# A graph network's second diffusion step: where a tile's logits, neighbour sums and mixed sums stand in the engines' order

## The diff under test

In the second step only, TensorE and ScalarE get another order, `half_ahead`. While the masked row of tile j is transposed and multiplied, the logits of the tile that VectorE takes up in the next half are made and copied, two chunks at a time in three places: behind the transposes and `turn`, behind the first half of `attend` and `mix`, and behind the second half of `attend`. The neighbour sums come last in the half and are those of the tile whose masked row is next. ScalarE's two first sums of a tile are split, and the copies of chunks stand ahead of the second sums, between the second and the first, and between the two first ones. On VectorE `finish` (the addition of the mixed sum to H) moves from ahead of the sorting to behind it. The first step keeps its order.

```diff
--- before.py
+++ after.py
@@ -1407,7 +1407,20 @@
                         (2, lambda p, q: attend(p, j, 0)), (mixed, lambda p, q: mix(p, 1 - j)),
                         (2, lambda p, q: attend(p, j, 1))]
 
-            in_order(pe, [*half(0, 3), *half(1, 2)], T // 2)
+            def half_ahead(j):
+
+
+                following, lag = 1 - j, 1 - j
+                chunks = [(lag, lambda p, q, n=n: logits(p, q, following, n)) for n in range(NL)]
+                rows = [(3 - j, lambda p, q, n=n: neighbours(p, following, n)) for n in range(3)]
+                return [(3, lambda p, q: all_transposes(p, j)), (4 - j, lambda p, q: turn(p, following)),
+                        *chunks[0:2], (3, lambda p, q: attend(p, j, 0)), (4 - j, lambda p, q: mix(p, following)),
+                        *chunks[2:4], (3, lambda p, q: attend(p, j, 1)), *chunks[4:], *rows]
+
+            if evals == 1:
+                in_order(pe, [*half(0, 3), *half(1, 2)], T // 2)
+            else:
+                in_order(pe, [*half_ahead(0), *half_ahead(1)], T // 2)
 
         @block.scalar
         def _(act):
@@ -1444,9 +1457,10 @@
                 act.wait_ge(mass_ready, t + 1)
                 act.activation(at(mass, q, j), at(mass, q, j), ACT.Exp, scale=-1.0).then_inc(exp_done, 1)
 
-            def sums(p, q, j, r, S):
+            def sums(p, q, j, r, S, which=(0, 1)):
                 t = p * 2 + j
-                for i, (func, a) in enumerate(((ACT.Relu, under), (ACT.Sign, signs))):
+                for i in which:
+                    func, a = ((ACT.Relu, under), (ACT.Sign, signs))[i]
                     n = 2 * r + i
                     if not (isinstance(t, int) and t == 0 and n == 0):
                         act.wait_ge(summed, t * 2 * evals + n)
@@ -1454,16 +1468,24 @@
                     act.activation(junk[:].bitcast(F8), rows_of(p, q, j)[:, 0:N], func, bias=S[q][:, j:j + 1], scale=-1.0,
                                    saturate=False, accum_out=at(a, q, j)).then_inc(summed, 1)
 
-            def first_sums(p, q, j):
+            def first_relu(p, q, j):
                 t = p * 2 + j
                 act.wait_ge(guessed, t * 2 + 1)
                 act.activation(first[q][:, j:j + 1], at(chance, q, j), ACT.Exp).then_inc(begun, 1)
                 act.wait_ge(begun, t * 2 + 1)
                 core.fence(act)
-                sums(p, q, j, 0, first)
+                sums(p, q, j, 0, first, (0,))
+
+            def first_sign(p, q, j):
+                t = p * 2 + j
+                sums(p, q, j, 0, first, (1,))
                 act.wait_ge(guessed, t * 2 + 2)
                 act.activation(at(bell, q, j), at(bell, q, j), ACT.Exp,
                                scale=0.5 / QUANTILE ** 2).then_inc(begun, 1)
+
+            def first_sums(p, q, j):
+                first_relu(p, q, j)
+                first_sign(p, q, j)
 
             def second_sums(p, q, j):
                 t = p * 2 + j
@@ -1489,18 +1511,27 @@
                 for n in range(NL):
                     evacuate(p, q, j, n)
 
-            products_0, products_1 = (2, lambda p, q: products(p, 0)), (3, lambda p, q: products(p, 1))
-            turned_0, turned_1 = ((2, lambda p, q, j=j: rows_turned(p, j)) for j in range(2))
-            logits_0, logits_1 = ((0, lambda p, q, j=j: all_evacuated(p, q, j)) for j in range(2))
-            exponentials_0, exponentials_1 = ((0, lambda p, q, j=j: exponentials(p, q, j)) for j in range(2))
-            first_0, first_1 = ((0, lambda p, q, j=j: first_sums(p, q, j)) for j in range(2))
-            second_0, second_1 = (0, lambda p, q: second_sums(p, q, 0)), (1, lambda p, q: second_sums(p, q, 1))
+            def half_ahead(j):
+
+
+
+                following, lag = 1 - j, 1 - j
+                chunks = [(lag, lambda p, q, n=n: evacuate(p, q, following, n)) for n in range(NL)]
+                return [(3, lambda p, q: rows_turned(p, j)), (4 - j, lambda p, q: products(p, following)),
+                        (1, lambda p, q: exponentials(p, q, j)), *chunks[0:2],
+                        (2 - j, lambda p, q: second_sums(p, q, following)), *chunks[2:4],
+                        (1, lambda p, q: first_relu(p, q, j)), *chunks[4:], (1, lambda p, q: first_sign(p, q, j))]
+
             if evals == 1:
+                products_0, products_1 = (2, lambda p, q: products(p, 0)), (3, lambda p, q: products(p, 1))
+                turned_0, turned_1 = ((2, lambda p, q, j=j: rows_turned(p, j)) for j in range(2))
+                logits_0, logits_1 = ((0, lambda p, q, j=j: all_evacuated(p, q, j)) for j in range(2))
+                exponentials_0, exponentials_1 = ((0, lambda p, q, j=j: exponentials(p, q, j)) for j in range(2))
+                first_0, first_1 = ((0, lambda p, q, j=j: first_sums(p, q, j)) for j in range(2))
                 in_order(act, [logits_0, turned_0, products_1, exponentials_0, first_0,
                                 logits_1, turned_1, products_0, exponentials_1, first_1], T // 2)
             else:
-                in_order(act, [logits_0, turned_0, products_1, exponentials_0, second_1, first_0,
-                                logits_1, turned_1, products_0, exponentials_1, second_0, first_1], T // 2)
+                in_order(act, [*half_ahead(0), *half_ahead(1)], T // 2)
 
         @block.vector
         def _(dve):
@@ -1837,8 +1868,8 @@
                 in_order(dve, [take_1, below_0, largest_0, below_1, finish_1,
                                 take_0, sort, keep_0, largest_1, keep_1, finish_0, check], T // 2)
             else:
-                in_order(dve, [take_1, largest_0, below_0, finish_1, sort_0, keep_0,
-                                (2, statistics), take_0, largest_1, below_1, finish_0, sort_1, keep_1, check], T // 2)
+                in_order(dve, [take_1, largest_0, below_0, sort_0, finish_1, keep_0,
+                                (2, statistics), take_0, largest_1, below_1, sort_1, finish_0, keep_1, check], T // 2)
 
 
 def filters(core, X3, W1, parts_in, weights_loaded, b):
```

## What the kernel has to compute

```python
def _top_p_attention(X, W1, W2, W3):
    q = X @ W1.T @ W2.T
    k = X @ W3.T
    logits = q @ k.T / TAU
    probs = jax.nn.softmax(logits, axis=-1)
    idx = jnp.argsort(-probs, axis=-1)
    sp = jnp.take_along_axis(probs, idx, axis=-1)
    cs = jnp.cumsum(sp, axis=-1)
    keep_sorted = cs - sp < TOP_P
    rows = jnp.arange(probs.shape[0])[:, None]
    mask = jnp.zeros(probs.shape, dtype=bool).at[rows, idx].set(keep_sorted)
    A = probs * mask
    return A / jnp.maximum(A.sum(-1, keepdims=True), 1e-12)
...
R = S + jnp.eye(N, dtype=X.dtype)
R = R / R.sum(-1, keepdims=True)
for n in range(STEPS):
    A = _top_p_attention(Xa, W1, W2, W3)
    Xf = R @ Xf
    Xa = A @ Xa
    Z = Z + Xf @ U1[n].T + Xa @ U2[n].T
h = X + Z
```

## Where the time went without the edit

| what | value |
|---|---|
| median of three runs | 3041.66 us |
| the profiled execution, its time | 3042.38 us |
| the profiled execution, its span in the profile | 3040.7 us |
| TensorE busy with matmuls | 2323.6 us, 76% of the span |
| VectorE busy | 1941.9 us, 64% |
| ScalarE busy | 1232.8 us, 41% |
| GpSimd busy | 638.9 us, 21% |

### Profiler output for the unedited kernel

One profiled execution on the slowest core, in us unless ns is written; L12 is line 12 of the kernel. 1 busy time (PEld: TensorE's weight loads), 2 busy tenths in 40 slices (PEclk: granted clock), 3 DMA queues, 4 the chain that ended last, 5 costly groups with the idle time before them and its releaser, 6 DMA issues. The chain is left out here.

```text
span 3040.7 us, 44231 instructions
## 1 busy us (share of the span) xinstructions
PE 2323.6 (76%) x14310; PEld 1704.2 (56%) x14310; DVE 1941.9 (64%) x4668; ACT 1232.8 (41%) x1981; POOL 638.9 (21%) x1649
## 2 busy tenths in 40 slices
PE   4499999498728999869825873877555499999999
PEld 3377777286406778758504752766444244444468
DVE  5567777433247786784338788888873577777741
ACT  3466555212356666642366763766412100000000
POOL 2000000200134443430044542545302200000000
PEclk9699999799759999989857987999777699999999
DMA  1322221063100000000100000000004000000012
GB/s 45 117 96 95 95 95 57 13 205 112 41 17 13 27 19 23 18 22 18 43 17 6 16 15 6 16 11 15 10 10 152 1 1 0 0 0 0 0 49 94
DMA packets 49299, 120.85 MB, mean 40 GB/s; under 512 B 5952, under 2 KB 24672, under 8 KB 45792
## 3 DMA queue, kind: packets, MB, share of 16 engines
q1 hardware_dynamic: 49120, 118.83, 11.3%
HBM read 93.85 MB, written 24.97 MB: 39 GB/s over the span
## 5 line engine op out<-in xcount | busy, mean ns | idle before, releaser
L1892 DVE SCALAR_TENSOR_TENSOR fil_acc<-bank,fil_node,fil_acc 128x256 f32<-128x256 f32 x682 | 330.0, 484 | 110.0 <-PE bank L1960 97.4
L1346 PE MATMUL bank<-idf,X 128*128 128x128 f32 x968 | 138.6, 306 | 205.3 <-DVE step_recips L1810 205.3
L1423 ACT ACTIVATE step_PT<-bank 128x512 f32<-128x512 f32 (+1 forms) x264 | 128.1, 575 | 371.1 <-PE bank L1346 371.1
L1958 PE MATMUL bank<-parts_in,fil_xTh 128*128 128x512 f16 x704 | 268.4, 381 | 0.0
L1959 PE MATMUL bank<-parts_in,fil_xTh 128*128 128x512 f16 x704 | 268.3, 381 | 0.0
L1960 PE MATMUL bank<-parts_in,fil_xTl 128*128 128x512 f16 x704 | 268.1, 381 | 0.0
L1356 PE MATMUL bank<-kH,qHL 128*128 128x512 f16 (+1 forms) x264 | 105.9, 401 | 195.0 <-ACT step_E L1432 150.4
L1346 PEld LDWEIGHTS bank<-idf,X 128*128 128x128 f32 x968 | 122.3, 157 | 217.4 <-DVE step_recips L1810 208.6
L722 PE MATMUL bank<-V,HL 128*128 128x256 f32 x968 | 236.0, 386 | 0.2
L1378 PE MATMUL bank<-H,step_PT 128*128 128x256 f32 x968 | 216.0, 379 | 0.0
L1378 PE MATMUL bank<-A,step_PT 128*128 128x256 f32 x968 | 216.0, 379 | 0.0
(11 more groups left out here) (382 smaller groups left out, 5056.7 us busy)
## 6 DMA issues: line engine op xcount, KB each, us to landing
gat_A<-in_adj SPq DMA_DIRECT2D x22, 1408.0 KB, 5.9
step_a<-adjT SPq DMA_DIRECT2D x44, 352.0 KB, 2.9
gcn_raw<-in_L_W SPq DMA_DIRECT2D x16, 512.0 KB, 4.8
split<-gcn_halves SPq DMA_DIRECT2D x16, 512.0 KB, 3.4
parts_in<-split SPq DMA_DIRECT2D x4, 2048.0 KB, 19.3
adjT<-gat_a SPq DMA_DIRECT2D x22, 352.0 KB, 2.3
gcn_a<-adjT SPq DMA_DIRECT2D x22, 352.0 KB, 4.0
out_a<-adjT SPq DMA_DIRECT2D x22, 352.0 KB, 2.9
```

The costliest lines, as they stand in the source:

```text
L1346: last = pe.transpose(p_bank[n % nb][:, i * 128:i * 128 + 128], M[j][:, (b + i) * 128:(b + i) * 128 + 128], core.idf[:])
L1423: act.activation(PT[:, b * 128:(b + m) * 128], p_bank[n % len(p_bank)][:, 0:m * 128], ACT.Copy).then_inc(pT_done, 1)
L1892: c(dve.scalar_tensor_tensor(out=acc[k][:], in0=ps, scalar=node[k][:, n:n + 1], in1=acc[k][:], op0=ALU.mult, op1=ALU.add))
L1958: pe.matmul(w_bank[n % 4][:], xTh[k][:, x], wh[:, blk], start=c == 0, stop=False)
```

## On the chip

Faster: a run takes 1.6% less time than it did.

The kernel after takes 2991.62 us (median of four runs, 2988.41 to 2994.66) against 3041.81 us before (also four runs): 50.2 us less, ratio 0.9839 with a 95% interval from 0.9827 to 0.985. The forecast was 3016 us with a range from 3000 to 3035 us; the direction was right, the size half of what came.

The account below looks back on a forecast made before the run. VectorE was taken to set the second step's round, with only its waiting removable: 3041.7 us, less 32 us of waits (about 22 for logits, some 10 for the mixed sum), plus 6.5 us coming back, about 3016 us, range 3000 to 3035 us.

Parts of the forecast that it names:

- That VectorE bounds the step and keeps its work: Second step: VectorE sets the round, its work is untouched by the change, and only its waiting can go.
- The logits' waits: `largest` on VectorE, second step: waits for copies of its logits, 16.7 and 10.7 us, shrink by about 22 us.
- the term for the mixed sum: `finish` on VectorE, second step: behind a sorting it finds its sum ready, so some 10 us of waits go.
- A wait of 5.5 us: Longest wait of `largest` in the rows read, put down to the filling of the pipeline and kept.
- That each wait can be subtracted by itself: VectorE's waits, second step: about 22 us for logits and some 10 us for the mixed sum, together 32 us.
- 6 to 7 us: Second step: part of the gain returning, at half a microsecond a round each for the guess chain and TensorE.
- TensorE's small slack: TensorE, busy 54.6 of 60 us, has almost no slack in a shorter round; half a microsecond a round comes back.
- the first term: GpSimd's guess chain to `below`: only 2 us left in the half without a settling; half a microsecond a round allowed.
- The distance of 22.2 us: Guess chain, second step: the secant's result for a tile came 22.2 us after the `largest` at 2043.20.
- The 8 us from there to its use: Guess chain: `below` used the secant's result some 8 us later, at 2073.55, in a half that held a settling.
- The sum: Whole kernel: 32 us of VectorE's waits go and 6.5 us come back, giving about 3016 us.

## Looking back

### Why the change gained twice what was forecast

**The main cause.** VectorE sets the pace of the second diffusion step, and in its rounds it waited at two places: for the copies of its next tile's logits, some 2 to 4 us in the half of a round without a settling, and for the mixed sum of an older tile, 0.7 us there and up to 1.4 us in some halves behind a settling. The change takes both waits out of the middle rounds and shortens those at the two ends of the step: VectorE's idle time in the step falls from 206.8 to 156.5 us while its work stays at 587 us, and the step shortens from 794.6 to 743.3 us. The two moves need each other. With the addition of the mixed sum moved alone the step was 16.2 us shorter, with the logits made ahead alone 17.9 us, with both 51.3 us; 17 us exist only together. The whole runs say the same: by their ratios to the kernel before (0.9953, 0.9943 and 0.9839) the moves are worth some 14, 17 and 49 us. A round without long tie work, from settling to settling, took 51.4 us before, 49.2 us with the addition moved alone, 50.3 us with the logits ahead alone, and 46.9 us with both.

**That VectorE bounds the step and keeps its work** held: 587.9 and 586.8 us busy, the flag reads in the settling 27.6 and 27.5 us.

**The logits' waits were forecast to shrink by about 22 us; they shrank by 38.1 us.** This is the step that failed, together with the term for the mixed sum below, and it failed in how the trace was read: the waits were right in kind, but added up over a stretch that was too short. The step was taken to last from about 1630 to 2230 us; it lasted from 1527 to 2322 us. A wait of 5.5 us that ended at 1661 us was taken for the filling of the pipeline and kept; it stood behind the filling and went like the others (27.5 us in the middle). The real filling, four waits of 47.3 us in all between 1527 and 1596 us, lay outside that stretch, and it gave 10.6 us. Moving only the copies of the second and third tile ahead did not give them: the time stayed as it was within the noise (ratio 0.9995, 0.9986 to 1.0005), as a wait of 8.9 us for the first threshold came up. The new order of copies, sums and exponentials as a whole gave them, also without the move of the addition; what in it is needed stays open.

**The wait for the mixed sum was forecast to shrink by some 10 us; it shrank by 20.2 us.** In the middle the 10.7 us went as said. The other 9.5 us lay in the last rounds behind 2230 us, again outside the stretch that was read. Of these, 6.1 us were two halves that still sort. The other 3.4 us go with TensorE's slower matmuls there: the first transposes of the last round took 4.96 us after 6.67 us of idle time before, and 2.82 us after 2.94 us of it in the kernel after, and the last mixing took 3.16 and 1.99 us.

**That each wait can be subtracted by itself** came out right for the two moves together, and that was luck: the forecast did not ask what one move does to the other's wait. For the logits alone it would have been wrong. With the logits ahead but the addition in its old place, the logits' waits fell by 38 us, yet the addition waited 63.4 instead of 44.4 us. TensorE had the mixed sum later: two chunks of logits now stand between the transposes and the product, and in the halves without a settling the sum was ready 10.5 us after the transposes began instead of 9.7 us, while VectorE came to it after 9.1 us in both kernels. In a half behind a settling, TensorE had stood idle for 4.85 us where it was 2.17 us before, its transposes ran at half the clock, and VectorE waited 2.1 us where it had not waited. Moved behind the sorting, the addition leaves TensorE some five microseconds more, and then nothing was left to wait for in the middle.

**6 to 7 us were forecast to come back; 7.9 us did**, but the nearness is in part luck. The forecast allowed half a microsecond a round for GpSimd's guess of the threshold and as much for TensorE's small slack; over the eleven rounds that it names this would be 11 us, and the 6.5 us that it took fit six or seven. All of the 7.9 us came as waits for the threshold, so the first term was over twice its share and the second cost nothing. Only 4.4 us stood in middle rounds, in four of them; 1.2 us stood at the filling and 2.3 us at the last tile. The reason given, chunk copies ahead of the second sums in a half without a settling, is borne out for five of the six waits: with the sums put first they were gone. The one at the last tile stayed at 2.3 us; no copy of logits stands ahead of its sums, and it came up (2.6 us) with the addition moved alone too. The distance of 22.2 us between a `largest` and a threshold, which the forecast quotes, pairs two tiles: by GpSimd's order that threshold is the one of the tile whose `largest` began at 2020.22 us. The 8 us from there to its use do belong together, and only these were used.

That TensorE's slack would cost time did not show in the middle rounds, where VectorE waited for neither its product nor its sum. It is near, though: with the sums put first and four chunk copies together behind them, TensorE waited 44 us more for its logits' banks, VectorE 8.7 us more for the product, and the step became 7.3 us longer.

**The sum.** Forecast 32 - 6.5 = 25.5 us. Measured 50.4 us in these three kinds of waits: 24.9 us more, of which 20.1 us stood at the two ends of the step that the forecast left out, 5.5 us in the wait taken for the filling and 0.7 us in the middle waits for the sum, less the 1.4 us by which more came back.

### What to carry to other kernels

Find the first and last instruction of a stage, by its own lines, before adding up its waits: the filling and the draining of a pipeline may hold half of them. Two waits of one engine in the same loop cannot always be priced one by one: taking one away may lengthen the other, so price them together, and look where the engine would arrive next. Work that is made ahead has a place of its own: two chunks of it ahead of a product made that product's sum 0.86 us late, and four copies together behind other work went with 44 us more of waits for their two banks.

### What the runs showed of the hardware

A small operation of GpSimd (128x2), which takes 0.19 us by itself, took 2.83 us when it began while VectorE's masking of a row, a `scalar_tensor_tensor` with two inputs in SBUF, was running (1999.48 to 2002.5 us). In the kernel after (GpSimd first, then VectorE):

```profile
1999.47 0.19 POOL L1281 TENSOR_TENSOR step_second<-step_second,step_E 128x1 f32<-128x1 f32 x1
1999.74 2.83 POOL L1307 TENSOR_TENSOR step_pa<-step_second,step_first 128x2 f32<-128x2 f32 x1
2002.69 0.68 POOL L1309 TENSOR_SCALAR step_pa<-step_pa 128x1 f32<-128x1 f32 x2
```

```profile
1999.48 3.04 DVE L1648 SCALAR_TENSOR_TENSOR X<-step_E,step_answer 128x2709 f32<-128x2709 f32 x1
2002.44 0.08 DVE L1648 DVE_READ_ACCUMULATOR X<-step_E,step_answer 128x1 f32 x1
```

This stands inside the chain that ends in the threshold, and is longer than the 1.20 us that `below` then waited. The kernel before had such an operation too (2.66 us at 1996.33): from its first operation on the second sums (L1279) to the threshold (L1319) this chain took 8.4 to 9.1 us there in 20 of 22 tiles and 6.1 us in two, and 8.7 us here, so in the middle rounds the length of the chain explains no difference. At the last tile it does: there the chain took 6.1 us before, and 8.8 us after, with one operation of 3.08 us beside the masking, and `below` waited 2.28 us. The Trainium skill, "SBUF — State Buffer", section "Who interferes with whom", states that a VectorE instruction with two SBUF inputs contends with a GpSimd instruction that reads SBUF, as its second input comes through the shared read interface; the trace agrees, with 2.83 instead of 0.19 us.

TensorE's clock has a part too. With the logits ahead and the addition in its old place, TensorE stood idle for 4.85 us before the transposes of one round, and they took 4.93 us at a granted clock of 0.50, that is 1.2 GHz. In the same round of the kernel after it stood idle for 2.19 us, and they took 2.83 us at 1.00, that is 2.4 GHz. Where VectorE waited less, TensorE so got back 2.1 us in that round. The length of the idle time does not settle it: in the kernel before, the transposes at 2069.73 us took 4.29 us after only 1.89 us of it, at a mean granted clock of 0.62. The Trainium skill, "TensorE: Matmul & The Clock Gate", Part 1, lists two states of the clock gate, 1.2 GHz and 2.4 GHz; the trace agrees, with 0.50 and 1.00 in the first two stretches.
